# Where two softmax maxima are subtracted: PE for the first ten tiles, VectorE for the last six, in a sequence block whose queues are written out by hand

## The chip, the cores and the metric

One core of one Trainium2 chip. The metric is the device time of one launch in microseconds (us). The engines are PE (TensorE), DVE (VectorE), ACT (ScalarE), POOL (GpSimd) and SP, which only issues the DMAs here.

## What is computed

A transformer block over x of 2 x 1024 tokens by 128 channels, fp32. First local attention in windows of 32 plus attention to 64 pooled latents, both gated, then a layer norm, then a gated feed-forward network (FFN) with two hidden layers of 512 and a second layer norm.

```python
Q, K, V = x @ wq, x @ wk, x @ wv                     # 16 heads of 8
sc = einsum('bhnid,bhnjd->bhnij', Qb, Kw) / sqrt(8)  # 32 queries, 64 keys, banded mask
out_local = softmax(where(mask, sc, -inf)) @ Vw
GQ, GK, GV = x @ wgq, pool16(x @ wgk), pool16(x @ wgv)   # 8 heads of 8, 64 latents
lsc = einsum('bhsd,bhnd->bhsn', GQ, GK) / sqrt(8)
rem = softmax(where(lmask, lsc, -inf)) @ GV @ r_out_w
x = layernorm(x + (sigmoid(gl) * out_local + sigmoid(gr) * rem) @ w_out)
h = silu(w1(x) * s1) * (w2(x) * s2)
h = gelu(h1(h) * ...); h = gelu(h2(h) * ...)
x = layernorm(x + w3(h) * s)
```

The latent mask is causal: tile t of a sequence sees 8 (t + 1) latents per head.

## The kernel before

The 2048 tokens are 16 tiles of 128, in 4 groups of four tiles (projections are made by group) and in 8 FFN batches of two tiles. Nothing is scheduled at run time: a table `ORDER` holds, for PE, ACT, DVE and POOL each, the sequence of steps as names such as `scores.3` (kind, tile) or `ffn.2.1.0` (batch, stage, part). Every engine runs its row strictly in that order, and steps wait for each other through semaphores. The steps that matter here, for tile t:

- `scores.t` (PE) writes the banded scores to `scores_ps`. `fold.t` (DVE) moves the older half of the band over the newer one, `max.t` (DVE) takes the negated row maximum into `mx`.
- `shift.t` (PE) adds `mx` to the scores in PSUM, by two matmuls of the identity with `mx` broadcast over 32 columns. Then `exp.t` and `th.t` (ACT) read PSUM: the exponential into `pr`, and the tanh of the gate's column. `scores.t+1` waits for both, since `scores_ps` has one buffer.
- `sum.t`, `recip.t`, `fac.t` (DVE), `norm.t` (POOL), `turn.t` (DVE, a transpose), `part.t` (POOL), `pv.t` (PE) finish the local attention of the tile.
- `lscores.t` (PE), `lmax.t` (DVE), `lsub.t` (DVE: scores in PSUM minus maximum, into `lpr` in SBUF), `lexp.t` (ACT, in place), then `lsum`, `lrecip`, `lnorm` (POOL), `lturn`, `lpv`, `remp`, `rem`, `rmt`: the latent attention. `lscores.t+1` waits for `lsub.t`.
- `comb`, `y`, `res`, `stats`, `aggr`, `eps` (DVE and PE), `rstd`, `x1_rows` (POOL), `x1_turn` (PE), `x1_hi` (ACT), `x1_lo` (DVE): output projection, first norm, and the norm's result split in two parts for the FFN.
- FFN: PE multiplies the weights' upper part with both parts of the activations; `silu`, `gelu`, `hi` run on ACT, `mul` on DVE, `lo` (the lower part of a hidden layer) on POOL, and on DVE for the last batch.
- At the start `split.0` to `split.3` (ACT, then POOL) split the four weight matrices, `check.i` (ACT) sums the lower part's absolute values. `flag.0` (DVE) makes of them a flag, and `flag.0` on PE turns a column by a matmul, waits for DVE's answer, loads it into a register and branches: the products with the weights' lower part run only if it is not zero (here it is).
- `out.k.g` puts the keys of group g into `kc`, by two ACT instructions with a mask of their own as scale.

Of the kernel before, what the change touches and what calls it, by code (L numbers as in the profile page):

```python
# [141 lines left out]
def ring_plan():  # L142

    order = []
    for kind, *at in work_of("PE"):
# [1191 lines left out]
```

## Time and profile before

| | |
|---|---|
| median of 3 runs | 205.48 us (203.02 to 205.65) |
| the profiled execution | 202.59 us, of which the span is 200.7 us |
| mean granted PE clock over the span | 0.981 |
| busy: PE, ACT, POOL, DVE | 180.8, 166.4, 158.7, 142.1 us |

The span runs from the first to the last instruction. Busy time counts an instruction from its start to its end, and matmuls overlap, so a busy PE can still have room. A wait with the releaser "issue" is one for which the profile shows no cause.

### The profile page before, as it was taken

How to read it: one execution, taken by the hardware profiler on the slowest of the kernel's cores; microseconds unless marked ns; L12 is line 12 of the kernel's file. 1: busy time of each engine (PE TensorE's matmuls, PEld its weight loads, DVE VectorE, ACT ScalarE, POOL GpSimd, SP SyncE). 2: the span in 40 equal slices, each digit the busy share in tenths (PEclk: the TensorE clock that was granted, in tenths of full speed). 3: DMA queues.
4: the chain of work that ended last, by engine and by line, in shares of the span. 5: the costliest groups of instructions: out<-in, count | busy, mean ns of one | idle time of the engine just before them, and what ended most of it. 6: DMA issues, size and time to landing. Idle time of an engine off the chain costs nothing. (4 is left out here: it accounts for less than half of the span.)

```text
span 200.7 us, 5545 instructions
## 1 busy us (share of the span) xinstructions
PE 180.8 (90%) x1990; PEld 151.6 (76%) x1990; DVE 142.1 (71%) x417; ACT 166.4 (83%) x333; POOL 158.7 (79%) x149
## 2 busy tenths in 40 slices
PE   8798989988699999999999999999999999799830
PEld 3375756766487987798879989978989999799720
DVE  2379999999889899658796556669973552474661
ACT  2798999689878898998898999899789898999510
POOL 2049989999889988995999799997989997836120
PEclk9999999999999999999999999999999999999975
DMA  6980410000000200000000000200000000000111
GB/s 207 332 302 11 158 52 5 0 3 0 5 0 3 57 0 0 7 3 0 0 3 3 0 0 5 59 21 3 26 3 3 0 0 14 19 26 3 52 28 31
DMA packets 6332, 7.26 MB, mean 36 GB/s; under 512 B 672, under 2 KB 5152, under 8 KB 6048
## 3 DMA queue, kind: packets, MB, share of 16 engines
q1 hardware_dynamic: 6304, 6.88, 10.5%
q8 instruction: 18, 0.29, 0.7%
q14 instruction: 10, 0.08, 0.1%
HBM read 5.83 MB, written 1.05 MB: 34 GB/s over the span
## 5 line engine op out<-in xcount | busy, mean ns | idle before, releaser
L562 POOL TENSOR_TENSOR h_lo<-hf,h_hi 128x512 fp32r<-128x512 f32 x42 | 53.5, 1284 | 6.2 <-ACT h_hi L710 6.0
L1197 PE MATMUL ring<-h_hi,w_hi 128*128 128x256 f32 x288 | 49.4, 293 | 2.1 <-ACT h_hi L710 1.3
L1197 PEld LDWEIGHTS ring<-h_hi,w_hi 128*128 128x128 f32 x288 | 39.2, 189 | 4.1 <-ACT h_hi L710 1.7
L578 POOL TENSOR_TENSOR prT<-pT,cst 128x1024 f32<-128x1024 f32 x16 | 37.9, 2379 | 0.5 <-DVE pT L902 0.4
L1201 PE MATMUL ring<-h_lo,w_hi 128*128 128x256 f32 x216 | 38.0, 283 | 0.0
L732 ACT ACTIVATE hf<-ring,sc 128x256 f32<-128x256 f32 x64 | 27.3, 472 | 8.0 <-PE ring L1213 7.8
L1201 PEld LDWEIGHTS ring<-h_lo,w_hi 128*128 128x128 f32 x216 | 30.9, 188 | 0.5 <-DVE h_lo L972 0.4
L710 ACT ACTIVATE h_hi<-hf 128x512 fp32r<-128x512 f32 x48 | 29.8, 632 | 1.3 <-DVE hf L964 1.0
L549 POOL TENSOR_TENSOR rs<-ve,negh 128x1 f32<-128x1 f32 (+1 forms) x24 | 14.6, 609 | 14.0 <-DVE ve L1000 13.1
L555 POOL TENSOR_TENSOR w_lo<-hf,w_hi 128x2048 fp32r<-128x2048 f32 (+2 forms) x4 | 12.7, 3185 | 10.7 <-ACT w_hi L753 10.7
L964 DVE SCALAR_TENSOR_TENSOR hf<-ring,sc,silu 128x256 f32<-128x256 f32 x32 | 14.7, 472 | 9.2 <-PE ring L1213 6.1
L1096 PE MATMUL scores_ps<-kc,qa 64*128 64x128 f32 x256 | 18.6, 283 | 2.7 <-ACT th L677 1.9
L1096 PEld LDWEIGHTS scores_ps<-kc,qa 64*128 64x128 f32 x256 | 15.6, 187 | 5.6 <-ACT th L677 4.1
L1197 PE MATMUL ring<-x_hi,w_hi 128*128 128x256 f32 x64 | 14.8, 312 | 3.4 <-DVE x_lo L1013 3.1
L586 POOL TENSOR_TENSOR pr<-pr,fac 128x512 f32<-128x512 f32 x16 | 16.9, 1055 | 0.7 <-DVE fac L880 0.2
L721 ACT ACTIVATE silu<-ring,sc 128x256 f32<-128x256 f32 x32 | 14.5, 471 | 2.8 <-PE ring L1213 1.9
L1213 PE MATMUL ring<-h_lo,w_hi 128*128 128x256 f32 x72 | 15.1, 282 | 0.0
L836 DVE COPY_PREDICATED scores_ps<-cst,scores_ps 128x496 f32<-128x496 int32 x16 | 10.7, 671 | 5.1 <-PE scores_ps L1096 4.9
L902 DVE STREAM_TRANSPOSE pT<-pr 128x512 f32<-128x512 f32 x16 | 11.1, 692 | 3.6 <-POOL pr L586 3.6
L604 POOL TENSOR_SCALAR x<-xr,mv,rs 128x128 f32<-128x128 f32 x16 | 12.9, 805 | 0.8 <-POOL rs L549 0.7
L1197 PEld LDWEIGHTS ring<-x_hi,w_hi 128*128 128x128 f32 x64 | 9.7, 189 | 4.9 <-issue 2.6
L1151 PEld LDWEIGHTS side<-prT,vx 128*32 128x32 f32 x624 | 8.9, 110 | 5.5 <-issue 4.5
(111 smaller groups left out, 425.8 us busy)
## 6 DMA issues: line engine op xcount, KB each, us to landing
hf<-ffn_w SPq DMA_DIRECT2D x2, 1024.0 KB, 9.3
xr<-x_rows SPq DMA_DIRECT2D x4, 256.0 KB, 3.3
out<-fin SPq DMA_DIRECT2D x8, 128.0 KB, 1.8
hf<-ffn_w SPq DMA_DIRECT2D x1, 512.0 KB, 6.5
xT<-x_cols SPq DMA_DIRECT2D x2, 256.0 KB, 6.0
first<-head SPq DMA_DIRECT2D x1, 388.0 KB, 3.2
first<-head SPq DMA_DIRECT2D x1, 320.0 KB, 3.6
hf<-ffn_w SPq DMA_DIRECT2D x1, 256.0 KB, 3.4
```

What stands on the lines that cost most here:

```text
L549: pool.tensor_tensor(rec, power, negh[:, 0:n], ALU.pow).then_inc(sem(signal), 1)
L562: pool.tensor_tensor(h_lo[stage][:, c, x], hf[stage][:, c, x], h_hi[stage][:, c, x].bitcast(F32), ALU.subtract).then_inc(sem(f"lo{stage}_r ...
L578: pool.tensor_tensor(prT[t % 2][:, :, :, :, :].rearrange("p c b h q -> p (c b) h q"), pT[t % 2][:, :, :, :].rearrange("p c b q -> p (c b) ...
L586: pool.tensor_tensor(r, r, fac[:, :].unsqueeze(2).to_broadcast([P, BPT * NC, W]), ALU.mult).then_inc(sem("norm_ready"), 1)
L710: act.activation(h_hi[stage][:, c, x], hf[stage][:, c, x], ACT.Copy).then_inc(sem(f"hi{stage}_ready"), 1)
L721: act.activation(silu[u % 2][:, :], bank(("ab", f, m))[:, 0:HN], ACT.Silu, scale=sc[:, j:j + 1]).then_inc(sem("silu_ready"), 1)
L732: act.activation(hf[stage][:, m, 0:n], bank(use)[:, x:x + n], ACT.Gelu, scale=s_h[stage - 1][:, m:m + 1]).then_inc(sem(f"hidden{stage}_rea ...
L964: dve.scalar_tensor_tensor(out=hf[0][:, j, h * HN:(h + 1) * HN], in0=bank(("ab", f, m))[:, HN:2 * HN], scalar=sc[:, M + j:M + j + 1], in1= ...
L1096: mm = pe.matmul(scores_ps[:, k, 128 * b:128 * b + 128], qa[r, w, :, :].rearrange("p a q -> p (a q)"), keys, start=(b == 0 and not first), ...
L1197: pe.matmul(o, w_hi[w][:, c], hi[k], start=(start and k == 0), stop=False, skip_group_check=True)
L1201: pe.matmul(o, w_hi[w][:, c], lo[k], start=False, stop=False, skip_group_check=True)
L1213: mm = pe.matmul(o, w_hi[w][:, cols[-1]], lo[-1], start=False, stop=True, skip_group_check=True)
```

## The change

For tiles 0 to 9 both maxima are added on PE (a new step `lshift.t`: one matmul of the identity with `lmx`, and `lexp.t` now reads PSUM). For tiles 10 to 15 both are subtracted by DVE (`lsub.t` as before, and a new step `sub.t` which writes scores plus negated maximum to `pr` in SBUF, where `exp.t` works in place). The keys of group 0 are written by one DVE instruction in place of two of ACT. `flag.0` of PE is cut in two: `wmax.0` turns the column, `flag.0` loads the flag later. The whole of `ORDER` is written anew.

```diff
+SHIFT = 10
+LSHIFT = 10
-        elif kind == "flag":
+        elif kind == "wmax":
-        "lpv.4 shift.6 scores.7 pv.3 proj.gkv.3 rem.4 y.3 shift.7 x1_turn.0 proj.k.2 pv.4 x1_turn.1 flag.0 "
+        "shift.7 wmax.0 x1_turn.1 lpv.4 lshift.7 proj.v.2 flag.0 scores.8 rem.4 ffn.0.0.0 lpv.5 lscores.8 ffn.0.0.1 "
...
+            def wait_shifted(t):
+                if t < SHIFT:
+                    act.wait_ge(sem("shift_done"), t + 1)
+                else:
+                    act.wait_ge(sem("sub_ready"), t - SHIFT + 1)
...
             def exp(t):
-                act.wait_ge(sem("shift_done"), t + 1)
-                if t >= 2:
-                    act.wait_ge(sem("pT_ready"), t - 1)
+                wait_shifted(t)
+                flat = pr[t % 2][:, :, :, :, :].rearrange("p x b y j -> p (x b y j)")
+                if t < SHIFT:
...
+                    return
+                act.activation(flat, flat, ACT.Exp).then_inc(sem("exp_ready"), 1)
             def latent_exp(t):
                 n = latents(t)
-                act.wait_ge(sem("lsub_ready"), t + 1)
                 r = lpr[t % 2][:, :, :, 0:n]
+                if t < LSHIFT:
+                    act.wait_ge(sem("lshift_done"), t + 1)
...
+                    act.activation(r, lscores_ps[:, :, :, 0:n], ACT.Exp).then_inc(sem("lexp_ready"), 1)
+                    return
+                act.wait_ge(sem("lsub_ready"), t - LSHIFT + 1)
...
+                if name == "k":
...
+                    dve.tensor_tensor(kc[:, :, 1:1 + GN // W, 1:1 + W],
+                                      bank(("k", g))[:, :].rearrange("p (b j) -> p b j", j=W).unsqueeze(1).to_broadcast(shape),
+                                      first[:, H_KM:H_KM + 2].unsqueeze(2).unsqueeze(3).to_broadcast(shape),
+                                      ALU.mult).then_inc(sem("kc_ready"), 2)
...
+            def subtract(t):
+
+                dve.wait_ge(sem("max_ready"), t + 1)
+                if t >= 2:
+                    dve.wait_ge(sem("pT_ready"), t - 1)
+                dve.tensor_tensor(pr[t % 2][:, :, :, :, :].rearrange("p x b y j -> p (x b y) j"), local,
+                                  mx[:, :].bitcast(F32).unsqueeze(2).to_broadcast([P, BPT * NC, W]), ALU.add).then_inc(sem("sub_ready"), 1)
...
             def scores(t):
-                    pe.wait_ge(sem("exp_ready"), t)
+                    if t <= SHIFT:
+                        pe.wait_ge(sem("exp_ready"), t)
             def latent_scores(t):
-                    pe.wait_ge(sem("lsub_ready"), t)
+                    pe.wait_ge(sem("lexp_ready"), t) if t <= LSHIFT else pe.wait_ge(sem("lsub_ready"), t - LSHIFT)
...
+            def latent_shift(t):
+                n = latents(t)
+                if t == 0:
+                    pe.wait_ge(sem("ident_ready"), 1)
+                pe.wait_ge(sem("lmax_ready"), t + 1)
+                m = lmx[:, :].rearrange("p (b c) -> p b c", c=LC).unsqueeze(3).to_broadcast([P, BPT, LC, n])
+                pe.matmul(lscores_ps[:, :, :, 0:n], ident_r[:, :], m, start=False, stop=True,
+                          skip_group_check=True).then_inc(sem("lshift_done"), 1)
...
+            def flag_turn(_):
                 pe.wait_ge(sem("w_max_ready"), 1)
...
+
+            def flag_load(_):
                 pe.wait_ge(sem("flag_ready"), 1)
```

What moves, at the places of which the prediction speaks. ACT at the start, from the table load on: `w_hi` is `split`, `kc`, `qa`, `gqa`, `qt` are group 0's `out.k`, `out.qa`, `out.gq`, `out.qt`, `pr` is `exp`, `lpr` is `lexp`. Before:

```order
2 L763 ACTIVATE warm<-warm 128x1
3 L639 ACTIVATE kc<-ring,first 128x16x32 x2
4 L630 ACTIVATE qa<-ring,first 128x16x32 x4
5 L663 ACTIVATE gqa<-ring 32x8x32 x4
6 L646 ACTIVATE qt<-ring 128x512
7 L753 ACTIVATE w_hi<-hf 128x1024
8 L692 ACTIVATE lpr<-lpr 128x8x8
9 L685 ACTIVATE pr<-scores_ps 128x512
10 L677 ACTIVATE th<-scores_ps 128x16
11 L753 ACTIVATE w_hi<-hf 128x2048
```

And now:

```order
2 L785 ACTIVATE warm<-warm 128x1
3 L633 ACTIVATE qa<-ring,first 128x16x32 x4
4 L775 ACTIVATE w_hi<-hf 128x1024
5 L649 ACTIVATE qt<-ring 128x512
6 L666 ACTIVATE gqa<-ring 32x8x32 x4
7 L775 ACTIVATE w_hi<-hf 128x2048
8 L696 ACTIVATE pr<-scores_ps 128x512
9 L686 ACTIVATE th<-scores_ps 128x16
10 L711 ACTIVATE lpr<-lscores_ps 128x8x8
11 L781 ACTIVATE hf,w_sum<-w_lo 128x1024
```

The keys are gone from ACT, and both `split.0` and `split.1` now stand ahead of the first exponential.

PE in the FFN's stretch, around the shift of tile 12 (before):

```order
302 L1213 MATMUL ring<-h_lo,w_hi 128x256
303 L1183 MATMUL side<-wo,comb 128x128
304 L1107 MATMUL scores_ps<-mx,ident_r 128x8x32 x2
305 L1176 MATMUL side<-remp,row 128x128
306 L1151 MATMUL side<-prT,vx 32x32 x4
```

and now, around the scores of tile 12, which no shift follows on PE any more:

```order
187 L1251 MATMUL ring<-h_lo,w_hi 128x256 x3
188 L1137 MATMUL scores_ps<-kc,qa 128x128 x8
189 L1201 MATMUL side<-prT,vx 32x32 x4
190 L1201 MATMUL side<-prT,vx 32x64 x12
191 L1201 MATMUL side<-prT,vx 32x32 x4
192 L1215 MATMUL side<-lprT,gvx 32x128 x2
```

DVE where the last tiles' attention ends (`xr` is `res`, `st` is `stats`, `mv` is `aggr`, the one-column `ve` is `eps`, `fin` is the second norm). Before:

```order
346 L964 SCALAR_TENSOR_TENSOR hf0<-ring2,sc,silu1 128x256
347 L929 TENSOR_TENSOR comb<-side0,rmt 128x128
348 L954 TENSOR_SCALAR ve<-mv 128x1
349 L939 SCALAR_TENSOR_TENSOR xr1<-side1,xr1 128x128
350 L964 SCALAR_TENSOR_TENSOR hf0<-ring1,sc,silu0 128x256
351 L1000 TENSOR_SCALAR ve2<-mv2 128x2
352 L945 BN_STATS st<-xr1 128x6
353 L949 BN_AGGR mv<-st 128x2
354 L964 SCALAR_TENSOR_TENSOR hf0<-ring2,sc,silu1 128x256
355 L1005 TENSOR_SCALAR fin0<-fin0,mv2,rs2 128x128 x2
356 L954 TENSOR_SCALAR ve<-mv 128x1
```

And now:

```order
342 L969 TENSOR_TENSOR comb<-side1,rmt 128x128
343 L1004 SCALAR_TENSOR_TENSOR hf0<-ring1,sc,silu1 128x256
344 L979 SCALAR_TENSOR_TENSOR xr1<-side0,xr1 128x128
345 L979 SCALAR_TENSOR_TENSOR xr1<-side1,xr1 128x128
346 L985 BN_STATS st<-xr1 128x6
347 L989 BN_AGGR mv<-st 128x2
348 L994 TENSOR_SCALAR ve<-mv 128x1
349 L1045 TENSOR_SCALAR fin0<-fin0,mv2,rs2 128x128 x2
350 L985 BN_STATS st<-xr1 128x6
351 L989 BN_AGGR mv<-st 128x2
352 L1030 BN_STATS st2<-fin1 128x6 x2
353 L994 TENSOR_SCALAR ve<-mv 128x1
```

The sums of tiles 14 and 15 now come together, and tile 15's variance (the last row) after the whole of tile 14's.

## Rows read from the trace of the kernel before

**Rows 1.** The page: busy time of the engines, and the chain's shares.
```profile
PE 180.8 (90%) x1990; PEld 151.6 (76%) x1990; DVE 142.1 (71%) x417; ACT 166.4 (83%) x333; POOL 158.7 (79%) x149
...
PE 23%; issue 2%; DVE 2%; ACT 1%; POOLq 0%; POOL 0%; DVEq 0%; ACTq 0%
```

**Rows 2.** Busy time by stretch (instructions in brackets), granted PE clock, DMA share, GB/s.
```profile
10.00:20.00 10.00, 8.85 (x79) 6.29 (x78) 8.60 (x24) 8.66 (x17) 7.14 (x4) 1.00 0.44 158
...
30.00:40.00 10.00, 9.44 (x147) 7.09 (x144) 9.62 (x27) 7.90 (x16) 9.66 (x7) 1.00 0.01 2
...
50.00:60.00 10.00, 8.24 (x135) 5.93 (x133) 8.87 (x26) 8.03 (x16) 8.59 (x7) 1.00 0.01 2
60.00:70.00 10.00, 10.00 (x130) 8.45 (x128) 8.69 (x26) 8.62 (x20) 9.64 (x11) 1.00 0.11 30
...
120.00:130.00 10.00, 10.00 (x125) 9.53 (x125) 6.67 (x25) 8.89 (x19) 9.96 (x11) 1.00 0.08 22
```

**Rows 3.** Groups by line and shape: busy us, mean ns, idle before.
```profile
L1107 PE MATMUL scores_ps<-mx,ident_r 128*128 128x256 f32 x32 | 8.0, 333 | 0.1
...
L685 ACT ACTIVATE pr<-scores_ps 128x512 f32<-128x512 f32 x16 | 9.6, 597 | 0.8 <-PE scores_ps L1107 0.6
...
L856 DVE TENSOR_TENSOR lpr<-lscores_ps,lmx 128x512 f32<-128x512 f32 x2 | 1.4, 686 | 0.0
...
L692 ACT ACTIVATE lpr<-lpr 128x512 f32<-128x512 f32 x2 | 1.3, 627 | 0.0
...
L856 DVE TENSOR_TENSOR lpr<-lscores_ps,lmx 128x64 f32<-128x64 f32 x2 | 0.4, 215 | 0.0
```

**Rows 4.** The chain that ended last: start, length, what.
```profile
186.60 0.48 PE ring L1197 x4
```

**Rows 5.** Timeline of the start, and one DMA row.
```profile
3.05 0.91 SPq L492 DMA_DIRECT2D hf<-ffn_w  x2
...
6.11 1.26 ACT L639 ACTIVATE kc<-ring,first 128x512 f32<-128x512 f32 x2 [3.90 <-PE ring L1070]
...
7.27 2.42 ACT L630 ACTIVATE qa<-ring,first 128x512 f32<-128x512 f32 x4
...
8.05 0.69 DVE L797 TENSOR_REDUCE xpool<-first 128x32 f32<-128x512 f32 x1 [0.17 <-DMA sc<-scales]
...
12.74 2.36 POOL L555 TENSOR_TENSOR w_lo<-hf,w_hi 128x1024 fp32r<-128x1024 f32 x1 [10.74 <-ACT w_hi L753]
...
13.89 1.91 ACT L753 ACTIVATE w_hi<-hf 128x2048 fp32r<-128x2048 f32 x1
...
14.08 1.16 PE L1096 MATMUL scores_ps<-kc,qa 64*128 64x128 f32 x16 [0.26 <-ACT th L677]
...
hf<-ffn_w SPq DMA_DIRECT2D x1, 512.0 KB, 6.5
```

**Rows 6.** Timeline of POOL, 16 to 38 us.
```profile
16.47 4.54 POOL L555 TENSOR_TENSOR w_lo<-hf,w_hi 128x2048 fp32r<-128x2048 f32 x1
...
21.34 2.35 POOL L578 TENSOR_TENSOR prT<-pT,cst 128x1024 f32<-128x1024 f32 x1
...
33.39 4.56 POOL L555 TENSOR_TENSOR w_lo<-hf,w_hi 128x2048 fp32r<-128x2048 f32 x1
```

**Rows 7.** Timeline at the flag.
```profile
52.12 0.14 DVE L1025 TENSOR_SCALAR flag<-flag_max 1x1 int32<-1x1 f32 x1
...
53.53 0.48 PE L1197 MATMUL ring<-x_hi,w_hi 128*128 128x256 f32 x2 [1.76 <-DVE x_lo L1013]
```

**Rows 8.** Who waited for whom: us in total, times, longest.
```profile
PEld scores_ps L1096 <- ACT th L677: 4.1, 5, 1.0
```

**Rows 9.** Timeline around the end of tile 15.
```profile
163.34 0.38 PE L1183 MATMUL side<-wo,comb 128*128 128x128 f32 x2
...
169.66 0.54 POOL L549 TENSOR_TENSOR rs<-ve,negh 128x1 f32<-128x1 f32 x1 [0.78 <-DVE ve L954]
...
173.12 0.48 PE L1197 MATMUL ring<-x_hi,w_hi 128*128 128x256 f32 x2 [1.18 <-DVE x_lo L1013]
```

More of the change, by code:

```diff
@@ L365, in seq_block @@
         mx = sb("mx", [P, BPT * NC], F32R)
-        lmx = sb("lmx", [P, BPT * LC])
         ident_r = sb("ident_r", [P, 128], F32R)
+        lmx = sb("lmx", [P, BPT * LC], F32R)
         den = sb("den", [P, BPT * NC])
@@ L680, in exp @@
             def exp(t):
-                act.wait_ge(sem("shift_done"), t + 1)
-                if t >= 2:
-                    act.wait_ge(sem("pT_ready"), t - 1)
-                act.activation(pr[t % 2][:, :, :, :, :].rearrange("p x b y j -> p (x b y) j"),
-                               scores_ps[:, :, :].rearrange("p k (r x) -> p (k r) x", x=2 * W)[:, :, W:2 * W], ACT.Exp).then_inc(sem("exp_ready"), 1)
+                wait_shifted(t)
+                flat = pr[t % 2][:, :, :, :, :].rearrange("p x b y j -> p (x b y j)")
+                if t < SHIFT:
+                    if t >= 2:
+                        act.wait_ge(sem("pT_ready"), t - 1)
+                    act.activation(pr[t % 2][:, :, :, :, :].rearrange("p x b y j -> p (x b y) j"),
+                                   scores_ps[:, :, :].rearrange("p k (r x) -> p (k r) x", x=2 * W)[:, :, W:2 * W],
+                                   ACT.Exp).then_inc(sem("exp_ready"), 1)
+                    return
+                act.activation(flat, flat, ACT.Exp).then_inc(sem("exp_ready"), 1)
             def latent_exp(t):
                 n = latents(t)
-                act.wait_ge(sem("lsub_ready"), t + 1)
                 r = lpr[t % 2][:, :, :, 0:n]
+                if t < LSHIFT:
+                    act.wait_ge(sem("lshift_done"), t + 1)
+                    if t >= 2:
+                        act.wait_ge(sem("lprT_ready"), t - 1)
+                    if t % TPB < 2:
+                        act.wait_ge(sem("lpr_zero"), 2 * (t // TPB) + t % TPB + 1)
+                    act.activation(r, lscores_ps[:, :, :, 0:n], ACT.Exp).then_inc(sem("lexp_ready"), 1)
+                    return
+                act.wait_ge(sem("lsub_ready"), t - LSHIFT + 1)
                 act.activation(r, r, ACT.Exp).then_inc(sem("lexp_ready"), 1)
@@ L801, in out_of @@
                 b, n0 = g // GPB, (g % GPB) * GL
-                if name == "v":
+                if name == "k":
+                    wait_full(dve, ("k", g))
+                    dve.wait_ge(sem("xT_in0"), 16)
+                    dve.wait_ge(sem("k_front"), g + 1)
+                    shape = [P, 2, GN // W, W]
+                    dve.tensor_tensor(kc[:, :, 1:1 + GN // W, 1:1 + W],
+                                      bank(("k", g))[:, :].rearrange("p (b j) -> p b j", j=W).unsqueeze(1).to_broadcast(shape),
+                                      first[:, H_KM:H_KM + 2].unsqueeze(2).unsqueeze(3).to_broadcast(shape),
+                                      ALU.mult).then_inc(sem("kc_ready"), 2)
+                elif name == "v":
                     wait_full(dve, ("v", g))
@@ L842, in row_max @@
                 dve.tensor_reduce(mx[:, :], local, AX.X, ALU.max, negate=True).then_inc(sem("max_ready"), 1)
+            def subtract(t):
+                dve.wait_ge(sem("max_ready"), t + 1)
+                if t >= 2:
+                    dve.wait_ge(sem("pT_ready"), t - 1)
+                dve.tensor_tensor(pr[t % 2][:, :, :, :, :].rearrange("p x b y j -> p (x b y) j"), local,
+                                  mx[:, :].bitcast(F32).unsqueeze(2).to_broadcast([P, BPT * NC, W]), ALU.add).then_inc(sem("sub_ready"), 1)
             def latent_max(t):
@@ L846, in latent_max @@
                 dve.wait_ge(sem("lscores_done"), t + 1)
-                dve.tensor_reduce(lmx[:, :], s, AX.X, ALU.max).then_inc(sem("lmax_ready"), 1)
+                dve.tensor_reduce(lmx[:, :], s, AX.X, ALU.max, negate=True).then_inc(sem("lmax_ready"), 1)
             def latent_subtract(t):
@@ L857, in latent_subtract @@
                                   lscores_ps[:, :, :, 0:n].rearrange("p b c n -> p (b c) n"),
-                                  lmx[:, :].unsqueeze(2).to_broadcast([P, BPT * LC, n]), ALU.subtract).then_inc(sem("lsub_ready"), 1)
+                                  lmx[:, :].bitcast(F32).unsqueeze(2).to_broadcast([P, BPT * LC, n]), ALU.add).then_inc(sem("lsub_ready"), 1)
             def row_sum(t):
@@ L1028, in _ @@
             dve.wait_ge(sem("sc_in"), 16)
-            do = {"pool": pool_x, "out": out_of, "fold": fold, "max": row_max, "lmax": latent_max,
+            do = {"pool": pool_x, "out": out_of, "fold": fold, "max": row_max, "sub": subtract, "lmax": latent_max,
                   "lsub": latent_subtract, "sum": row_sum, "recip": reciprocals, "fac": factor, "lsum": latent_sum,
@@ L1256, in _ @@
             general = []
-            def flag_load(_):
+            def flag_turn(_):
                 pe.wait_ge(sem("w_max_ready"), 1)
@@ L1268, in _ @@
                 pe.matmul(ring[0][:, :], idle[:, :], idle[:, :].unsqueeze(1).to_broadcast([P, 4, 128]), start=True, stop=True)
-            do = {"proj": proj, "scores": scores, "shift": shift, "lscores": latent_scores, "pv": pv, "lpv": latent_pv, "rem": remote, "y": y,
-                  "x1_turn": x1_turn, "ffn": ffn, "flag": flag_load}
+            do = {"proj": proj, "scores": scores, "shift": shift, "lscores": latent_scores, "lshift": latent_shift, "pv": pv, "lpv": latent_pv, "rem": remote, "y": y,
+                  "x1_turn": x1_turn, "ffn": ffn, "wmax": flag_turn, "flag": flag_load}
             split = 1 + list(work_of("PE")).index(("flag", 0))
```

171 rows, old and new, of the table ORDER are left out of this document.

## The prediction

> **What bounds the kernel now.** I read the page first. PE is busy 90% of the span, and the chain that ended last is PE alone except for crumbs [rows 1]; both say "PE", but a busy PE is not a full one, so the next view is busy time by stretch. There are two kernels in one. From 10 to 60 us attention runs alone: DVE and POOL are near full (9.62 and 9.66 of 10 us) while PE loads weights for only 7.09 [rows 2]; PE has room there. From 60 us on the FFN is mixed in, PE is busy all the time and its weight load goes up to 9.53 of 10, with POOL at 9.64 and 9.96 and ACT at 8.62 and 8.89 beside it; DVE is the slack engine, 6.67 [rows 2]. So a matmul costs nothing before 60 us and its full issue time after; a DVE instruction costs its time before 60 us and little after. POOL, whose work the change leaves as it is, is nearly full in both.
>
> **Work taken and given.** Issue time of a matmul of 256 columns in a stream: four in 0.48 us, 0.12 us each [rows 4]; a shift's pair has that shape [rows 3] and reads 0.24, not the 333 ns of one, which overlaps its neighbour.
> - Shifts of tiles 10 to 15 leave the full stretch of PE: 12 x 0.12 = 1.4 us. A pair breaks a stream of FFN matmuls, and a break may cost up to one more issue time each: 0 to 0.7. I take 1.4.
> - Ten `lshift` come in, of 64 to 512 columns. Eight lie ahead of the FFN's bulk, where PE has room: nothing. Those of tiles 8 and 9 lie in it, one weight load and few columns each, at 0.12 as the nearest matmul: +0.2.
> - DVE loses ten `lsub`: eight forms from 215 to 686 ns [rows 3], 3.5 us together, and the two narrowest again, 4.0 us in the first 80 us. It gains the keys: 512 columns more cost 686 - 215 = 471 ns per 448, so 1024 columns are about 1.2 us. Net in the front -2.8 us. It gains six `sub` of 128x512 late, at 686 ns as `lsub`'s same shape: 4.1 us, into an engine with 3.3 of 10 us free: nothing, unless an FFN `mul` queues behind one. Bound: all 4.1.
> - ACT loses the two key instructions, 1.3 us [rows 5], all at the start. `exp` from SBUF costs as `lexp` does, 627 against 597 ns [rows 3]: 6 x 0.03 = 0.2. The number of table loads is 24 in both orders, by following which of exponential, silu and gelu comes next.
>
> One might hope that ten `lsub` fewer on DVE would also make POOL faster. The trace gives POOL 2.36 us for a 128x1024 step at 12.74, when DVE has little to do [rows 5], and 2.35 for one of the same size at 21.34, in DVE's full stretch [rows 6]: nothing is slowed there now. The Trainium skill ("SBUF — State Buffer", section on who interferes with whom) states that a DVE tensor-tensor operation gets in the way of GpSimd's reads when both its inputs are in SBUF; `lsub`, `sub` and the keys have one in PSUM. By that rule the change neither frees nor blocks POOL, and the trace agrees.
>
> **The start.** Before, the keys (ACT, 6.11) precede the queries (7.27 to 9.69), and the scores follow. Changed: queries 6.1 to 8.5 on ACT, keys on DVE, which is held by the scales' DMA until 8.05 [rows 5], so 8.05 to 9.25. Scores can start about 0.4 us earlier. But the gain does not arrive: DVE's queue holds `pool.x0` (0.69) and `out.gk.0` ahead of `fold.0`, and the latter waits for a matmul behind `scores.0`; I get `fold.0` at 11.4, no earlier than before.
> On ACT both splits stand ahead of `exp.0` now. The first weights, issued at 3.05, take 6.5 us [rows 5], so `split.0` runs from about 9.7 to 10.8; then `qt` 0.6, `gq` 1.6, `split.1` 1.9: `exp.0` starts at 14.9 and `th.0` ends at 15.7. Before, `th.0` was done when PE started `scores.1` at 14.08 [rows 5]. So tile 1 starts 1.6 us later.
> For POOL, walked through with the same durations: `split.0` starts at 10.8 in place of 12.74, but then POOL waits for `split.1` until 14.9, which ends at 19.4 (before 21.0, with `lnorm.0` and `norm.0`, 1.3 us, already behind it). Then `lnorm.0` and `norm.0` wait for DVE (19.9), and `part.0` for `turn.0`, which stands after `fac.1` and `max.2` on DVE: 23.9, before 21.34 [rows 6]; two other POOL steps now lie ahead of it. Summed to the end of `split.2`, when both orders have done the same steps, POOL stood at 37.95 before (33.39 + 4.56) and stands at about 39.0 now: +1.0. Against that stand POOL's own gaps: 0.34 + 1.41 + 0.36 = 2.1 us in the stretches from 30, 50 and 60 us [rows 2], which another engine ended. With DVE 2.8 us lighter I let half of them close, -1.0, and take the front as 0, with ends +1.0 (none closes) and -1.1 (all do).
>
> **The flag.** PE stands still for 1.76 us until 53.53, while the flag is ready at 52.26 [rows 7]. With the column turned earlier the wait for DVE goes, 0.5 us; the 1.27 us from the flag to the next matmul (load and branch) stay. Bounds 0 and -1.76; I take -0.4.
>
> **The last tile.** `y.15` (163.34) leads to `rstd.15` only at 169.66 and to the last batch's first matmul at 173.12, after a gap of 1.18 us [rows 9]. In the new order `y.15` stands three FFN parts and a transpose later, some 2.8 us, `y.14` just ahead. DVE then does `res` twice, `stats`, `aggr`, `eps` of 14, two `fin` and the same of 15 in one go, about 2.7 us, and POOL both norms, 2.7; before, it idled in queues for the same. I get the turn 0.4 us later: +0.4, bounds -0.6 (the gap halves) and +2.
>
> **Sum.** Against the profiled execution, 202.59 (span 200.7 and 1.9 around it): -1.4 + 0.2 + 0 - 0.4 + 0.4 = -1.2. That execution is below the median of the runs shown (203.02, 205.48, 205.65), by 2.9 us; the same -1.2 from the median is 204.3. Which of the two levels a run falls in I cannot tell from the trace, so the range holds both. About 2%, 4 us, is what a measurement of this kernel can tell from no change.
>
> **Rivals.**
> - *The front collapses earlier* (faster). If POOL's gaps close fully (-2.1, not -1.0), the flag's whole wait goes (-1.76, not -0.4) and the breaks in the stream cost their 0.7: -1.1 - 1.4 - 0.7 = -3.2 more, -4.4 in all: 201.1. For: DVE is at 9.62 of 10 there. Against: POOL is at 9.66 in the same stretch, and its own work does not shrink.
> - *The latent chain goes through ACT* (slower). `lscores.t+1` waited for `lsub.t`, a DVE step; for tiles up to 10 it waits for `lexp.t`, so for `lshift` on PE and then ACT's queue, with `check` in it and a table load ahead of `exp.8`. Behind the wait on PE stand `pv`, `rem`, `y` and from tile 8 on FFN parts. The nearest wait is that of `scores` for `th`, 4.1 us in 5 times, 0.82 each [rows 8]. Ten of them are 8.2 us; PE's room before 60 us swallows them until they delay `lnorm` on POOL. Half of them on the path, and the start's +1.0 not recovered, is -1.2 + 4.1 + 1.0 = +3.9 or 209.4; all of them +8.0. It decides from the point where more than about half the ten end later than the PE step behind them needs. Against: the new order puts steps between `lshift` and the next `lscores` nearly everywhere.
> - *PE's relief is not taken* (no change). POOL at 9.96 and ACT at 8.89 where PE is full [rows 2]: if `lo` on POOL sets the pace, the 1.4 us turn into a wait of PE for POOL. Then +0.2, 205.7.
> - *The step is not what it says.* If `sub` delayed `mul` by its full time: +4.1 - 1.2 = +2.9, 208.4; the new `lshift` running as two passes would double 0.2 only.
>
> **How the numbers follow.** Forecast (-3 to +1 from before's median, centre 204.3) 0.45; relief not taken 0.17; front collapses 0.22; latent chain 0.10; `mul` delayed 0.06. Only the collapse lies beyond -4 us in most of its width, and the latent chain beyond +4 in most; with a little of the forecast's spread between the two levels of runs: faster 0.23, same 0.66, slower 0.11. The range takes the collapse's better half and the delayed `mul` in: 199.8 to 208.
>
> **What would show it.** Right: PE's weight load near 9.5 of 10 from 100 us on; first matmul of the FFN at 52 to 54 us; tile 1's scores near 15.7; POOL without gaps from 20 to 60 us; the last batch at about 171.5 to 172.5. Wrong: PE waits on `lexp` of more than 4 us in total, a first FFN matmul before 50 or after 56 us, or DVE's `mul` waits growing after 80 us.

## The result and the profile after

| | kernel before | changed kernel |
|---|---|---|
| median of 20 runs each, alternating | 205.22 us (201.37 to 208.10) | 204.81 us (203.12 to 206.40) |
| mean, standard deviation | 204.65, 2.05 | 204.68, 1.00 |
| profiled execution: span, granted PE clock | 200.7 us, 0.981 | 203.6 us, 0.980 |

The ratio of the changed kernel to the kernel before is 1.0112, 95% interval 1.0073 to 1.0151: slower by 1.1%, inside the 2% that I had called no change, but on the other side of zero from my -1.2 us. This ratio takes only runs within 1.5% of each kernel's fastest, which is 7 of 20 for before (mean 202.24) and 18 of 20 for the changed one (204.50); the means of all 20 are equal (0.03 ± 1.0). So the loss is one of the best runs, not of the mean, and there are two questions: where the changed kernel is slower in its best runs, and why its runs lie closer together.

The page of the changed kernel, against [rows 1]:

```profile
PE 181.5 (89%) x1988; PEld 151.3 (74%) x1988; DVE 140.1 (69%) x414; ACT 164.9 (81%) x331; POOL 158.9 (78%) x149
...
PEclk9997999999999999999999999999999999999995
```

PE's busy time did not shrink (181.5 us, 180.7 in a second trace of the changed kernel, 180.8 before), though twelve shifts went and ten `lshift` came. DVE lost 2.0 and ACT 1.5 us. Now busy time by stretch in the changed kernel (columns as in [rows 2]):

```profile
30.00:40.00 10.00, 8.90 (x85) 6.51 (x77) 9.37 (x29) 8.37 (x17) 9.37 (x6) 1.00 0.08 29
...
50.00:60.00 10.00, 9.36 (x114) 7.27 (x115) 8.67 (x27) 7.53 (x17) 7.43 (x5) 1.00 0.01 2
60.00:70.00 10.00, 9.37 (x158) 7.44 (x157) 8.21 (x30) 7.37 (x17) 9.82 (x13) 1.00 0.03 7
...
120.00:130.00 10.00, 10.00 (x84) 9.56 (x84) 5.86 (x15) 9.61 (x22) 8.99 (x8) 1.00 0.01 3
```

At 50 us PE is fuller than before (9.36 for 8.24). Later it is emptier. The same view of PE alone in stretches of 20 us (length, busy us with the count, granted clock, DMA share, GB/s), first the changed kernel, then the kernel before:

```profile
80.00:100.00 20.00, 18.28 (x257) 1.00 0.01 3
...
160.00:180.00 20.00, 17.01 (x172) 1.00 0.03 8
```

```profile
80.00:100.00 20.00, 19.80 (x229) 1.00 0.01 2
...
160.00:180.00 20.00, 18.82 (x190) 1.00 0.05 15
```

That is 3.3 us of PE lost in these two stretches, more than the front gained (18.81 busy from 40 to 60 us for 16.83). The waits behind it, from PE's timeline and the view of who waited for whom (us in total, times, longest), the last row for 140 to 160 us:

```profile
98.94 0.35 PE L1226 MATMUL side<-remp,row 128*128 128x128 f32 x1 [1.15 <-DVE x_lo L1053]
```

```profile
PE ring L1247 <- ACT hf L754: 1.8, 2, 1.0
PE ring L1247 <- DVE x_lo L1053: 1.2, 1, 1.2
...
PE ring L1247 <- DVE hf L1004: 1.0, 1, 1.0
```

From the end of one matmul's issue to the next, the pauses are 1.31 us (`rem`, at 97.5), 0.98 (ahead of batch 6, at 160.3), 1.14 (ahead of its second stage, at 169.6) and 1.35 (ahead of batch 7, at 175.1). In the same stretches the kernel before has only the last one [rows 9]. The last row above is a fourth, smaller loss: at 150.2 us PE waits 0.99 us for DVE's first product of batch 5, and 0.41 in the kernel before. The changed kernel's first pause is not of PE's or DVE's own making. DVE, then POOL, at that place:

```profile
96.02 1.92 DVE L920 SCALAR_TENSOR_TENSOR fac<-th,rden 128x16 f32<-128x16 f32 x1
97.86 0.68 DVE L874 TENSOR_REDUCE mx<-scores_ps 128x16 fp32r<-128x512 f32 x1
...
98.54 0.25 DVE L1053 TENSOR_TENSOR x_lo<-side,x_hi 128x128 fp32r<-128x128 f32 x1
```

```profile
95.90 1.32 POOL L565 TENSOR_TENSOR h_lo<-hf,h_hi 128x512 fp32r<-128x512 f32 x1
97.14 0.76 POOL L600 TENSOR_TENSOR lpr<-lpr,rlden 128x320 f32<-128x320 f32 x1
```

`fac` writes 16 columns; its shortest takes 0.13 us and the median 0.17. This one takes 1.92, from just after POOL's first instruction starts to the end of its second, and `x_lo` of tile 5 stands behind it with the bank that PE needs. The second trace of the changed kernel (a_again) has the same: 1.91 us.

The pause of 1.14 us, ahead of batch 6's second stage, is ACT's. `gelu.5.2.0` may start only when batch 4's output product `ffn.4.3.0` has been made on PE. In the order of before that product stands ahead of batch 5's stage 2, in the new one behind three of its four parts. ACT there, before and in the changed kernel:

```profile
164.55 1.28 ACT L732 ACT_TABLE_LOAD   x1
```

```profile
168.64 1.28 ACT L754 ACT_TABLE_LOAD   x1 [2.28 <-PE ring L1263]
```

In the new order ACT waits 2.28 us for PE, loads its table only then, and PE waits in turn for the gelus behind the load. For the pause of 0.98 us the view names ACT's gelu too; what made that one late no run isolates.

### The profile page after: what moved, and what is told of

Read it like the earlier page. It is cut to its first block, busy times and chain, and to the rows that moved or that the text cites. A ratio compares the mean times of both kernels' runs of the same rounds, so it can differ in the third digit from the quotient of the medians.

```text
span 203.6 us, 5532 instructions
## 1 busy us (share of the span) xinstructions
PE 181.5 (89%) x1988; PEld 151.3 (74%) x1988; DVE 140.1 (69%) x414; ACT 164.9 (81%) x331; POOL 158.9 (78%) x149
## 3 DMA queue, kind: packets, MB, share of 16 engines
q1 hardware_dynamic: 6304, 6.88, 10.4%
## 4 chain that ended last, share of the span: by engine, by line
PE 73%; ACT 11%; issue 9%; DVE 4%; POOL 0%; POOLq 0%; DVEq 0%; ACTq 0%
PE ring L1247 21%; PE ring L1251 12%; PE scores_ps L1137 8%; PE ring L1263 7%; PE lscores_ps L1166 4%; PE ring L1110 4%; PE side L1201 4%; PE side L1215 3%; PE side L1233 2%; PE side L1226 2%; PE ring L1320 2%; ACT gqa L666 1%; PE ring L1096 1%; ACT w_hi L775 1%; ACT h_hi L732 1%
## 5 line engine op out<-in xcount | busy, mean ns | idle before, releaser
L565 POOL TENSOR_TENSOR h_lo<-hf,h_hi 128x512 fp32r<-128x512 f32 x42 | 53.5, 1288 | 8.7 <-ACT h_hi L732 8.4
L552 POOL TENSOR_TENSOR rs<-ve,negh 128x1 f32<-128x1 f32 (+1 forms) x24 | 14.6, 610 | 13.0 <-DVE ve L1040 10.6
L1004 DVE SCALAR_TENSOR_TENSOR hf<-ring,sc,silu 128x256 f32<-128x256 f32 x32 | 14.9, 477 | 9.6 <-PE ring L1263 4.7
L1137 PE MATMUL scores_ps<-kc,qa 64*128 64x128 f32 x256 | 19.3, 290 | 2.0 <-ACT th L686 1.0
L1137 PEld LDWEIGHTS scores_ps<-kc,qa 64*128 64x128 f32 x256 | 16.2, 192 | 6.0 <-ACT th L686 3.3
L1263 PE MATMUL ring<-h_lo,w_hi 128*128 128x256 f32 x72 | 15.1, 282 | 0.0
L754 ACT ACT_TABLE_LOAD x9 | 11.5, 1283 | 2.4 <-PE ring L1263 2.3
L1166 PE MATMUL lscores_ps<-gkc,gqa 128*128 128x32 f32 (+7 forms) x64 | 12.8, 323 | 0.0
L1263 PE MATMUL ring<-x_lo,w_hi 128*128 128x256 f32 x64 | 12.8, 281 | 0.0
```

The lines of the kernel that those rows point to most:

```text
L565: pool.tensor_tensor(h_lo[stage][:, c, x], hf[stage][:, c, x], h_hi[stage][:, c, x].bitcast(F32), ALU.subtract).then_inc(sem(f"lo{stage}_r ...
L754: act.activation(hf[stage][:, m, 0:n], bank(use)[:, x:x + n], ACT.Gelu, scale=s_h[stage - 1][:, m:m + 1]).then_inc(sem(f"hidden{stage}_rea ...
L1004: dve.scalar_tensor_tensor(out=hf[0][:, j, h * HN:(h + 1) * HN], in0=bank(("ab", f, m))[:, HN:2 * HN], scalar=sc[:, M + j:M + j + 1], in1= ...
L1137: mm = pe.matmul(scores_ps[:, k, 128 * b:128 * b + 128], qa[r, w, :, :].rearrange("p a q -> p (a q)"), keys, start=(b == 0 and not first), ...
L1166: mm = pe.matmul(lscores_ps[:, 2 * k:2 * k + 2, :, 0:n].rearrange("p b c n -> p (b c) n"), gqa[:, w, :, :].rearrange("p a q -> p (a q)"), ...
L1263: mm = pe.matmul(o, w_hi[w][:, cols[-1]], lo[-1], start=False, stop=True, skip_group_check=True)
```

## The experiments

All means are of all runs, since the ratios drop different shares of each kernel's runs; "low" is the mean time at PE's lower clock, 1.2 of 2.4 GHz (twice the span times one less the granted clock). "Against before" is the difference from the mean of the kernel before on the same chip, same minutes (204.4 to 205.2). The changed kernel itself stands at -0.1 over 32 runs; it did not run beside the edits made of it, so a difference from it goes by its mean of 204.49 or by these -0.1.

| run | runs | mean | against before | ratio, 95% interval | low |
|---|---|---|---|---|---|
| a_again | 12 | 204.17 | -0.4 | 1.0056 (1.0016 to 1.0097) | 5.6 |
| b_fill | 12 | 205.12 | +0.5 | 1.0068 (1.0031 to 1.0104) | 9.4 |
| a_fill | 12 | 205.28 | +0.7 | 1.0135 (1.0065 to 1.0204) | 5.5 |
| b_sub | 12 | 205.32 | +0.7 | 1.0040 (0.9988 to 1.0092) | 11.2 |
| b_flag | 12 | 204.48 | -0.7 | 0.9975 (0.9925 to 1.0025) | 10.6 |
| a_flag | 6 | 207.84 | +2.7 | 1.0113 (1.0033 to 1.0193) | 10.6 |
| a_tail | 6 | 212.05 | +6.9 | 1.0366 (1.0294 to 1.0438) | 13.0 |
| a_lsub | 6 | 208.05 | +2.9 | 1.0165 (1.0107 to 1.0224) | 9.4 |
| a_tail2 | 6 | 207.97 | +3.6 | 1.0183 (1.0134 to 1.0232) | 12.6 |
| a_fix | 6 | 206.82 | +2.4 | 1.0127 (1.0079 to 1.0174) | 12.3 |
| a_shift16 | 6 | 217.94 | +13.6 | 1.0634 (1.0548 to 1.0721) | 16.7 |
| b_lshift | 6 | 209.70 | +5.3 | 1.0233 (1.0162 to 1.0304) | 15.1 |
| a_xlo5 | 12 | 204.10 | -0.3 | 1.0045 (1.0000 to 1.0090) | 7.8 |
| a_best | 6 | 205.73 | +1.3 | 1.0112 (1.0023 to 1.0202) | 10.9 |
| a_keysact | 6 | 210.13 | +5.7 | 1.0311 (1.0198 to 1.0425) | 17.4 |
| b_keysdve | 12 | 204.12 | -0.3 | 0.9975 (0.9917 to 1.0034) | 10.2 |
| a_best2 | 12 | 202.30 | -2.1 | 0.9956 (0.9919 to 0.9992) | 7.9 |
| b_flagkeys | 12 | 203.35 | -1.0 | 0.9960 (0.9908 to 1.0012) | 8.7 |

Names beginning with a_ are the changed kernel with an edit, those with b_ the kernel before with one. The kernel before ran 110 times beside them: mean 204.59, 10.4 us low.

### What spreads the runs

**a_again** is the changed kernel unedited. 

> The changed kernel once more, unedited, beside the kernel before on one chip. Theory 1 (the two kernels take the same time on average and differ in their spread, which comes from how long PE's clock is at its lower level): means within 0.5%, and the longer a run's clock is low the longer the run. Theory 2 (the new order is itself slower by 1%): 2 us more than before in the mean of the five rounds.

**b_fill** and **a_fill** put small matmuls on idle data ahead of PE's waits between 7 and 19 us, 46 in the first and 56 in the second (I wrote 52 ahead of the run; the edit and its trace have 56):

```diff
             for kind, *at in islice(work_of("PE"), split):
+                filler(FILL.get((kind,) + tuple(at), 0))
                 do[kind](*at)
```

> The kernel before with 46 small matmuls of zeros, whose result nobody reads, put between 7 and 19 us into PE's stream ahead of its waits (8 before the first scores, 8 and 16 before those of tiles 1 and 2, fewer before the shifts). Theory 1: PE's clock does not fall in the attention's front any more, the granted clock of the runs is 0.98 or more and the slow half of the kernel before's runs (205 to 208 us) is gone, median near 202.5. Theory 2: no change in the spread, or 0.5 us slower by the fillers.

> The changed kernel with 52 such matmuls ahead of PE's waits between 7 and 19 us. Theory 1: the stretch of 3.4 us at the lower clock near 18 us goes, 1 to 1.7 us faster than the changed kernel, median near 203. Theory 2: as the changed kernel, 204.7.

Measured: the time of a run follows its time at the lower clock, with 0.38 us per us in 36 runs of before and a correlation of 0.86. The times at the lower clock come in steps. All kernels have it behind the last FFN work (from 193 us in the trace of before, from 199 in that of the changed kernel), and some runs have one or more stretches of 3.4 us besides. In the 110 runs of before, 54 with at most 8.9 us low have a mean of 203.2, 43 with 8.9 to 12.5 have 205.5, and 13 with more have 207.2. Of the changed kernel's 32 runs, 21 have at most 7 us (mean 204.0), 11 have 7 to 11.5 (205.4), none more. So among the runs without such a stretch it is 0.8 ± 0.4 us slower, among those with one it is not (-0.1 ± 0.4), and more of its runs are of the first kind: that is how the means come out equal. In its own profiled execution a stretch of 3.4 us at the lower clock lies at 17.9 us, with gaps of PE ahead of it of 0.6 to 1.1 us from one matmul's start to the next, at 12.8, 15.7 and 16.6; a_again's has the same pauses and no such stretch. Filling the pauses gave no gain: b_fill has no run above 206.1 and none below 204.4, and a_fill's trace shows no low stretch at the start and its mean is 0.8 us above the changed kernel's. Why low stretches are rarer in the changed kernel stays open.

The clock is not all that spreads the runs. From the end of the last `fin` to the end of the span the traces of before and of the changed kernel take 4.3 and 4.0 us, a_again's takes 2.3, a_flag's 2.4 and all others 3.5 to 4.4. So a_again's span is only 0.3 us longer than that of before (201.0 for 200.7), while its last `fin` ends 2.3 us later (198.7 for 196.4). A single span says less than the place of a step inside it.

### One part of the change at a time

**b_sub**, the late half alone in the order of before, `sub` behind `max` (for tiles 10 and 13 behind a transpose that follows it):

```diff
+SHIFT = 10, LSHIFT = 0
-"... shift.12 lpv.10 lscores.13 ..."     (PE; the shifts of 10 to 15 go)
+"... max.12 sub.12 ..."                  (DVE; so for 11, 12, 14 and 15)
+"... turn.8 sub.10 ... turn.11 sub.13 ..."
```

> The kernel before, with one part of the change: for tiles 10 to 15 DVE subtracts (a step behind the maximum and the transpose two tiles back) and PE's shifts are gone; all else in the old order. By the prediction's term PE's full stretch loses 1.4 us: 1.4 us faster than before. If POOL or ACT set the pace there: 0. If the new DVE steps delay the FFN's multiplications: up to 4 us slower.

Measured +0.7 ± 1.0: the forecast of 1.4 us less lies outside, no change lies inside. The six subtractions cost DVE 4.1 us of busy time (691 ns each), as worked out, and PE's 1.4 us are not in the time. What takes their place no run shows. At 160 to 180 us PE is exactly as busy as without (18.81 for 18.82).

**b_flag** and **a_flag**, the column of the flag:

```diff
b_flag  -"... shift.7 x1_turn.0 proj.k.2 pv.4 x1_turn.1 flag.0 ..."             (PE; flag.0 turns and loads)
        +"... shift.7 wmax.0 x1_turn.0 proj.k.2 pv.4 x1_turn.1 flag.0 ..."
        -"... turn.5 x1_lo.0 ... lrecip.6 flag.0 eps.2 ..."                      (DVE)
        +"... turn.5 flag.0 x1_lo.0 ... lrecip.6 eps.2 ..."
a_flag  -"... shift.7 wmax.0 x1_turn.1 lpv.4 lshift.7 proj.v.2 flag.0 ..."
        +"... shift.7 x1_turn.1 lpv.4 lshift.7 proj.v.2 wmax.0 flag.0 ..."
```

> The kernel before with one part of the change alone: the column of the weights' maxima turned on PE right behind the shift of tile 7, DVE's two small steps on it right behind the turn of tile 5, and the load of the flag left where it was. Theory A, that the pause ahead of the load brings a stretch at PE's lower clock in part of the runs: the mean of all runs falls from 204.6 to 203.4 to 204.0, and the mean time at the lower clock (twice the span times one less the granted clock) from 10.4 to 7 to 8.5 us. Theory B, that the clock has nothing to do with the flag and only the wait for DVE goes: 0.0 to 0.5 less, 204.1 to 204.6, and 10 us at the lower clock as before. Theory C, that the wait is all load and branch: no change.

> The changed kernel with the column turned right ahead of the load again. Theory A: the pause of 1.8 us ahead of the load is back and a low stretch with it in part of the runs; the changed kernel's mean of 204.2 to 204.7 becomes 205.2 to 205.9 and its 5.6 to 7.2 us at the lower clock 8 to 10. Theory B: 0.0 to 0.5 more and no more time at the lower clock.

In the old order PE's pause goes from 1.92 to 1.30 us and the time by -0.7 ± 1.1; the time low stays (10.6 against 11.3), so theory A falls there. In the new order the turned-back column costs 2.8: PE pauses 2.18 us, DVE, whose flag step stands where it was, waits 1.33 us for PE, and in that trace 6.8 us at the lower clock follow from 56.2 us on. How the 2.8 divide between these no run isolates. DVE waiting for PE:

```profile
52.86 0.28 DVE L1061 TENSOR_REDUCE flag_max<-ring 1x1 f32<-1x128 f32 x1 [1.33 <-PE ring L1310]
```

**a_lsub**, **a_shift16**, **b_lshift**, who subtracts:

```diff
a_lsub     LSHIFT = 0, no lshift on PE, lsub.t behind lmax.t on DVE
a_shift16  SHIFT = 16, shift.10 to shift.15 on PE six items behind the scores, no sub on DVE, exp.11 ahead of remp.10
b_lshift   LSHIFT = 6, lshift.0 to lshift.5 on PE behind the latent scores, lexp.4 ahead of remp.2
```

> The changed kernel with the latent maxima of all tiles subtracted on DVE, none added on PE, its order otherwise kept. Theory E, that the latent chain through ACT and PE costs the schedule of the front: the mean falls by 0.5 to 1.5, to 203.0 to 204.0, the first FFN matmul stands near 53.5 us. Rival, that the extra pass on DVE costs more than PE's ten matmuls of 0.1 us and the wait for ACT: the mean rises by 0.3 to 2.5, to 204.8 to 207, and DVE's sums and turns come later.

> The changed kernel with the maxima of tiles 10 to 15 added on PE again, six items behind their scores, and none subtracted on DVE. Theory G, by the prediction's own term: PE gets 1.4 us more work where it is full, and the mean rises by 0.8 to 1.6, to 205.0 to 206.3. Theory H, that the twelve matmuls fill pauses which PE has anyway behind 80 us in the new order (18.3 to 18.5 busy of 20 us at 80 to 100, 17.0 to 17.3 at 160 to 180): within 0.5 of 204.2 to 204.7.

> The kernel before with the latent maxima of tiles 0 to 5 added on PE and not subtracted on DVE, the rest of its order kept but for two of ACT's exponentials one or two steps earlier. Theory I, that DVE is what the front waits for and PE's adding costs next to nothing there: the first FFN matmul 0.5 to 2 us earlier (53.5 in the kernel before), the mean 0.3 to 1.5 less, 203.3 to 204.8. Rival, that PE now waits for ACT's latent exponentials: the first FFN matmul 1 to 4 us later, the mean 0.5 to 3 more, 205.2 to 208.

a_lsub: +3.0 over the changed kernel, on the rival's side and above its 2.5. In the new order the lighter DVE is a condition, not a gift. a_shift16 brought a wait of 4.5 us at 90.4 us of its own and tells only that positions matter; theories G and H both fell, and the price of the late shifts in the new order stays open. b_lshift: PE waits 2.0 us for the latent exponential, ACT's `exp` waits 4.0 us for PE, and the first FFN matmul comes at 60.7 us (53.5 before). PE is at the lower clock for 10.2 us of that front, from 11.6 us on, so the +5.3 is not the wait alone. That is my rival "the latent chain goes through ACT", real, but in an order that was not written for it. The row of that wait, 8 to 60 us:

```profile
PE lscores_ps L1160 <- ACT lpr L708: 2.0, 2, 1.6
```

**a_keysact** and **b_keysdve**, the first keys:

```diff
a_keysact  -DVE "out.k.0 pool.x0.0 ..."   +ACT "out.k.0 out.qa.0 ..."
b_keysdve  -ACT "out.k.0 out.qa.0 ..."    +DVE "out.k.0 pool.x0.0 ..."
```

> The changed kernel with the first group's keys copied by ACT, ahead of its queries, and not by DVE. By the prediction (ACT relieved of 1.3 us at the start, DVE 1.2 us busy where it waits anyway) the front starts later: first scores 1.0 to 1.3 us later, the mean 0.8 to 1.6 more, 205.0 to 206.3. Rival, that the start waits for transfers: within 0.4 of 204.2 to 204.7.

> The kernel before with the first group's keys copied by DVE, not ACT. If ACT's two copies in a row are what the first scores wait for: first scores 1.0 to 1.3 us earlier, the mean 0.5 to 1.3 less, 203.3 to 204.2. If the pooled queries or the transfers set them: within 0.4 of the kernel before.

The same edit is worth 0.3 us in the old order and 5.8 in the new. With the keys back on ACT in the new order, tile 1's scores start 7.5 us behind tile 0's (5.3 in the changed kernel), and PE is at the lower clock from 11.2 to 28.3 us of that trace. Over its six runs 17.4 us are low against 6.6 in the changed kernel; at 0.38 us per us (an estimate, from the kernel before) that is about 4 of the 5.8. I had expected 0.8 to 1.6.

**b_flagkeys** (the two parts that the old order can hold, together): 

> The kernel before with two parts of the change alone: the first group's keys on DVE and the flag's column turned behind the shift of tile 7, DVE's steps on it behind the turn of tile 5. If both add up: 0.5 to 1.2 less than the kernel before, 203.2 to 204.0. If the time at the lower clock decides and neither part touches it: within 0.5 of 204.2 to 204.6.

Measured 203.35, -1.0 ± 1.1: not told apart from nothing.

### The three pauses

**a_tail** moved tile 14's last steps (`y`, `res`, `stats`, `rstd`, `x1_turn`) forward alone. 

> The changed kernel with tile 14's last steps as early as in the kernel before: its y ahead of batch 5's second stage on PE, its first sum and statistics on DVE ahead of x_lo of tile 12, its normalisation on POOL ahead of lo of batch 4, its turn ahead of batch 5's third stage. Theory D, that the 1.4 us which the changed kernel loses between batches 6 and 7 comes of tile 14's rows being late: the mean falls by 1.0 to 1.4, to 202.9 to 203.4, and batch 7's first matmul stands 13.7 to 14.2 us behind batch 6's (15.1 now). Rival, that tile 15 or the DVE's queue sets batch 7: within 0.4 of the changed kernel, 204.0 to 204.7, and the distance stays at 14.8 or more.

Both fell: +6.9, and batch 7 stands 18.5 us behind batch 6. PE reached `y.14` before DVE's `comb.14` and waited 2.9 us.

**a_tail2** puts everything from batch 5's first stage on in the old order, **a_fix** moves besides one step on DVE, and **a_xlo5** moves that step alone:

```diff
a_tail2  rows of PE, ACT, DVE, POOL from ffn.5.0.0, silu.5.0, mul.5.0, lo.5.0.0 on: same items, order of before
a_fix, a_xlo5
         -"... fold.13 recip.11 lrecip.12 fac.11 max.13 aggr.8 x1_lo.5 ..."
         +"... fold.13 x1_lo.5 recip.11 lrecip.12 fac.11 max.13 aggr.8 ..."
```

> The changed kernel with the items of all four engines from batch 5's first stage on put in the order that they have in the kernel before. Theory F, that the new order's front is 2 us better filled and its end has three pauses on PE of its own (0.98, 1.14 and 1.35 us ahead of batch 6, of batch 6's second stage and of batch 7, of which the kernel before has only the last), set by the order of the end: the first two go, the mean falls by 1.5 to 2.1 from 204.2 to 204.7, to 202.1 to 203.2, and batch 7's first matmul stands 13.6 to 14.2 us behind batch 6's (15.1 now). Rival, that the front delivers the last tiles so late that the end waits whatever its order: within 0.5 of the changed kernel, 203.7 to 205.2, distance 14.8 or more.

> As the run before with, besides, DVE's x_lo of tile 5 four steps earlier, right behind the masking of tile 13, since it holds a bank that PE waits 1.31 us for at 96.6 us. Theory F: a further 0.6 to 1.3 less, 201.0 to 202.6. Rival, that the wait moves to the next one in the middle (the projection and scores behind it): a further 0.0 to 0.5, and the gap of 1.31 stands at another place within 10 us.

> The changed kernel with one step moved: DVE's x_lo of tile 5 right behind the masking of tile 13. If the pause of 1.31 us at 96.6 us is part of what the new order lost, and nothing waits behind it: the mean falls by 0.8 to 1.3, to 203.1 to 203.7 from 204.2 to 204.7. If the next wait takes its place: within 0.4.

a_tail2 took both late pauses away: batch 7 begins 13.7 us behind batch 6, as forecast. But `y.14` again met a late `comb.14` and PE waited 3.9 us, with 6.8 us of lower clock behind it. a_fix against a_tail2: -1.15, the pause at 97 us gone. a_xlo5: the pause gone although `fac` still takes 1.66 us there, since `x_lo.5` now stands ahead of it; PE 19.31 busy of 20 at 80 to 100 us, and from the first scores to batch 7's first matmul 165.3 us in the trace for 166.6 in a_again's. In the runs its mean is 0.4 below the changed kernel's, within the spread; its six runs with under 8 us low include four at 202.2 to 203.8.

**a_best** moved `comb.14` ahead of the store's normalisation `fin.1` and `y.14` two items later; **a_best2** besides put `fin.1` and `stats2.2` behind the four products of batch 5, where the changed kernel has them:

```diff
a_best   -"... eps2.1 recip.15 fin.1 comb.14 mul.5.0 ..."   (DVE)
         +"... eps2.1 recip.15 comb.14 fin.1 mul.5.0 ..."
a_best2  +"... eps2.1 recip.15 comb.14 mul.5.0 eps.13 mul.5.1 mul.5.2 mul.5.3 lrecip.15 fac.15 fin.1 stats2.2 ..."
```

> The run a_fix with comb of tile 14 ahead of the store's normalisation on DVE and y of tile 14 two items later on PE, so that PE doesn't wait 3.9 us at 147 us. The theory that the three pauses are the whole loss: 201.0 to 202.8, below both kernels, and batch 7's first matmul at 172.5 to 174.5 of the trace. Rival, that each repair of the end brings a wait elsewhere: 203.5 to 205.

> The run a_best with DVE's normalisation and statistics of store 1 behind the four products of batch 5, as in the changed kernel. If the three pauses at 97, 159 and 168 us are the loss, and the wait at 149 us was the normalisation's: the wait falls from 2.95 to 1.2 us or less, batch 7's first matmul stands 163.5 to 165.5 us behind the first scores (166.6 in the changed kernel's fastest trace, 163.1 in the trace of before), and the mean falls to 201.2 to 203.0, below the kernel before (204.2 to 204.6). Rival, that another wait takes its place: 203.5 to 205.5.

In a_best DVE's normalisation stood ahead of the product that PE needs, and took 2.50 us for two beside POOL. DVE, POOL and PE there:

```profile
149.20 2.50 DVE L1043 TENSOR_SCALAR fin<-fin,mv,rs 128x128 f32<-128x128 f32 x2 [1.18 <-POOL rs L550]
151.62 0.47 DVE L1002 SCALAR_TENSOR_TENSOR hf<-ring,sc,silu 128x256 f32<-128x256 f32 x1
```

```profile
149.15 2.47 POOL L563 TENSOR_TENSOR h_lo<-hf,h_hi 128x512 fp32r<-128x512 f32 x2
```

```profile
152.15 1.22 PE L1245 MATMUL ring<-h_hi,w_hi 128*128 128x256 f32 x4 [2.79 <-DVE hf L1002]
```

a_best2, same place and PE by stretch:

```profile
149.50 0.48 DVE L1002 SCALAR_TENSOR_TENSOR hf<-ring,sc,silu 128x256 f32<-128x256 f32 x1 [1.66 <-PE ring L1261]
```

```profile
150.03 0.74 PE L1245 MATMUL ring<-h_hi,w_hi 128*128 128x256 f32 x4 [0.87 <-DVE hf L1002]
```

```profile
80.00:100.00 20.00, 19.44 (x263) 1.00 0.01 3
...
160.00:180.00 20.00, 18.81 (x189) 1.00 0.03 9
```

The wait is 1.03 us, first scores to batch 7 takes 165.0 us; the changed kernel's own trace has 168.2, and both have one low stretch near the same place (19.6 and 17.9 us). Mean 202.30 ± 0.3, 2.2 below the changed kernel (on another chip) and 2.1 ± 0.8 below the kernel before beside it: this version beats both. By its best runs the lead over the kernel before is small: ratio 0.9956, and among runs with at most 8.9 us low -0.6 ± 0.5 (11 of its 12, 12 of the 23 beside it). The rest is that its low stretches are rare, which stays open. Against the changed kernel the same comparison gives -1.7 ± 0.4, which is more than its loss of 0.8, and nothing of the arithmetic had to be undone. That the three pauses are this gain is shown for them together, with the order from batch 5's first stage on taken back; only the first was taken away alone.

## Why the prediction was wrong

Right was that the change moves the time by less than 2%, and the time of the median: 204.81 for 204.3. That time owes something to luck, since only the runs' two levels bring the medians so near. Wrong was the side: without a low stretch it is 0.8 us slower, and by its best runs 1.1%. Point by point:

- **Which step failed.** The sum said -1.2: 1.4 us less for PE, 0.4 for the flag, +0.4 for the last tile. I priced edits one at a time and took the order for a carrier of them. The order is the larger part of this change, and its new places were put at nothing without a reason. It brought three pauses on PE that no term named, 1.31 + 0.98 + 1.14 = 3.4 us by the trace. From the first scores to batch 7 the kernel before takes 163.1 us and a_again 166.6, which is 3.4 more. The run that takes the first pause away (a_xlo5) gains 1.3 in the trace and 0.4 in the mean, within the spread; the one that takes all three away (a_best2) gains 3.2 and 2.2.
- **Last tile, +0.4** is the term that was mis-sized. Batch 7 begins 15.1 us behind batch 6, 13.7 before: +1.4, and the 0.98 ahead of batch 6 comes on top. The walk through DVE and POOL itself held: tile 15's rows leave POOL 11.5 us behind batch 6's first matmul (11.8 before). I had left out PE. It reached tile 15's turn only at 13.4 us (12.3 before), since it had stood the 1.14 us ahead of batch 6's second stage, behind the gelu that waits for `ffn.4.3.0`. I had also called `y.14` "just ahead" of `y.15`; four FFN parts stand between them (164.39 and 168.40).
- **Late shifts, -1.4.** PE's weight load at 120 us is 9.56 of 10, near the 9.5 I named, but it was 9.53 before; from 100 to 160 us it is 8.90 of 10 for 8.93, so the sign tests nothing. b_sub gives +0.7 ± 1.0, so -1.4 lies outside. "Relief not taken", 0.17, was the better reading for this part: the price of a matmul there is not its issue time. That POOL sets the pace, which [rows 2] suggest with 9.96 where PE is full, was not tested.
- **The front, 0.** I let half of POOL's gaps close. They did not: from 20 to 60 us POOL is busy 34.3 of 40 us (35.2 in a_again) for 37.7 before.
- **Start.** `split.0` ran at 7.89 and `exp.0` at 12.84, not 9.7 and 14.9: I had taken [rows 5]'s 6.5 us of the first weights' transfer as fixed, and it took 3.8 here. Tile 1 began 5.3 us behind tile 0 (4.1 before), 1.2 later; I said 1.6. The first scores start at 8.3 and 9.0 us in the changed kernel's two traces and at 10.0 before, so the 15.7 I named was no test; it was 13.6.
- **Keys on DVE**: 1.22 us, as worked out (1.2), but at 6.61 and not at 8.05: the scales' transfer, which I had taken from [rows 5] as what holds DVE, did not hold them.
- **DVE and `mul`.** `sub` takes 691 ns and delays nothing by itself (b_sub): forecast 0, right. From 80 us on DVE's longest waits ahead of `mul` are 1.8 us for PE and 1.9 for ACT (1.5 and 1.0 before); the one that PE waits longer for, `mul.5.0` (0.99 us for 0.41), has `sub.15` 19 steps ahead of it on DVE. The range's upper end of 208 left out the 208.4 of this rival, which I said it took in.
- **Flag, -0.4**: -0.6 in the trace of b_flag, -0.7 ± 1.1 in its runs. In the old order that fits, though the runs alone don't tell it from nothing. In the new order turning the column back costs 2.8 us (a_flag).
- **Latent chain, 0.10.** In the changed kernel PE's wait for `lexp` is 0.4 us in all; ACT waits 5.7 for `lshift`. The mechanism exists (b_lshift, +5.3) and the new order avoids it. Saying that it puts steps between was right.
- **POOL is not slowed.** True as I put it, and beside the point. It is DVE that is slowed by POOL: `fac` averages 524 ns before (shortest 164, longest 1823). The Trainium skill ("SBUF — State Buffer", on who interferes with whom) says that whichever of the two starts first keeps the other out for its whole instruction. I had used that rule for the edited instructions alone. `fac` has both inputs in SBUF, and the trace agrees that it is held: 1.92 us beside POOL's 1.32 and 0.76. It goes beyond what the Trainium skill says there, for `fac` was held until the second of POOL's two instructions had ended, not the first.
- **What I named as tests.** First FFN matmul 54.6 (a_again 53.7) for 52 to 54, batch 7 at 176.5 and 175.6 for 171.5 to 172.5: this one was the right test, and it failed.

What stays open: why low stretches are rarer in the changed kernel, what holds the time where the late shifts were taken away, what they would cost in the new order, and what made the gelu ahead of batch 6 late.
